# Eight-core decoder kernel: one tile's order and scale arithmetic in the ternary feed-forward part, the order of the last causal products, and products of zeros in six TensorE gaps

## The chip, the cores and the metric

The kernel runs on all 8 cores of one Trainium2 chip. Each core computes 128 rows of the output by itself; the cores exchange nothing. The metric is the device time in microseconds of the slowest core.

## The reference, cut to what matters

The input is x of shape (4, 256, 256) with a context of shape (4, 256, 64). Two layers follow each other, and each adds a part to x and normalises the sum. The change lies in the third part (the ternary feed-forward part of the first layer) and in the fourth (causal attention of the second layer).

```
act_quant(x):    scale = 127 / clip(max|x| per token, 1e-5);  round(x * scale) / scale
weight_quant(w): scale = clip(mean|w|, 1e-5);  clip(round(w / scale), -1, 1) * scale
h_bitlinear(x, w) = act_quant(fwht(x)) @ weight_quant(w).T      # fwht: Walsh-Hadamard rotation

x = norm(x + decayed attention(x))                # 32 heads of 8
x = norm(x + top-k graph of the context)
gate, up = h_bitlinear(x, w_gate), h_bitlinear(x, w_up)         # 256 -> 1024
x = norm(x + h_bitlinear(silu(gate) * up, w_down))              # 1024 -> 256
x = norm(x + causal attention(x) with latent keys and values)   # 16 heads of 16
x = norm(x + cross attention(x, context))         # 32 heads on 8 key heads
x = norm(x + two of eight experts(x))
```

## The kernel before, in words

Each engine has one instruction stream, written out by hand, and semaphores order the engines among each other. An engine works strictly in the order of its stream. The four parts of the program are `layer0` (up to the end of the feed-forward part), `causal`, `cross_attention` and `experts`. A core holds two tiles of 128 tokens, called a = 0 and 1; of the arrays of 1024 hidden values it treats two halves of 512.

In the feed-forward part a tile goes through these steps:

- TensorE rotates the tile (`rotate`). VectorE's `quantise(a)` takes the largest magnitude of each token (L1003) and makes from it the factor for rounding (`s[:, 3]`) and the factor by which ScalarE's Silu multiplies (`s[:, 4]`); it signals both by `am1`. ScalarE's `rounded(a)` (L737) waits for that, TensorE turns the rounded values, ScalarE brings them to bf16.
- VectorE makes the weights ternary, half by half: `ternary_gate`, `ternary_up`, `ternary_down`, all at L1055. TensorE's `gate_up(a, half)` multiplies by one half of the gate weights (L554) and then by one half of the up weights (L558).
- ScalarE's `gate(a, half)` (L741) applies Silu, VectorE's `hidden(a, half)` (L1017) multiplies by the up product. In ScalarE's stream `rounded(1)` stands ahead of `gate(0, 1)`.
- Two levels of additions on VectorE (`sums(a, level)`, L814, two instructions each) and of subtractions on GpSimd (L814 too) begin the rotation of the 1024 values. For tile 1 a third level (`last_butterfly`, L819) waits until all eight additions and all eight subtractions are done. TensorE finishes the rotation (`turn_hidden`, `rotate_hidden`).
- VectorE's `quantise_hidden(a)` (L1027 to L1037) finds the second scale in a chain of tiny operations, each waiting for the one before through `link`. ScalarE rounds (L756), TensorE turns (`turn_hidden_rounded`, L604), and `down(a)` (L615) multiplies by the down weights. `down(0)` waits for `ternary_down(1)`, which VectorE runs after both scale chains.

The causal part starts with transposes of the context (L1136), waits for the late weights, and then for the first tile's normalised tokens: `turn(0)` (L1144), `latents(0)` (L1150), then keys and values from the latents (L1165). Its end is, for two pairs of head groups: the products' copy on VectorE (L1390), `turn_values` (L1280), a division on VectorE, `turn_back` (L1285), a copy on ScalarE, `project` (L1289).

`warm_up(M, at, n)` (L189) issues n products of a tile of zeros, 128x128 by 128x512 in bf16, into a PSUM bank whose content nobody needs. Some stand in the stream before the change too.

Of the kernel before, what the change touches and what calls it, by code (L numbers as in the profile page):

```python
# [37 lines left out]
EPS = 1e-5  # L38
# [11 lines left out]
ALU = mybir.AluOpType  # L50
# [64 lines left out]
def link(eng, tally, ins):  # L115

    eng.wait_ge(tally.sem, tally.inc(ins))
# [177 lines left out]
def layer0(M):  # L295
    nc, inp = M.nc, M.inp
# [94 lines left out]
    def tensor(pe):  # L391
# [186 lines left out]
        def rotate_hidden(a):  # L578

            if a:  # L580
                for half in range(2):
                    pe.wait_ge(hT_sb, 2 * a + half + 1)
                    for j in range(HJ):
                        last = nc.tensor.matmul(hbank(a, half)[:, j * P:(j + 1) * P], HT[a][:, half * HJ + j, :], M.HAD[:, 0:P],
                                                start=True, stop=True)
                    last.then_inc(h2, 1)
                return
            pe.wait_ge(hT_sb, 2)
            for j in range(HJ):
                out = hbank(a, j // 2)[:, (j % 2) * S:(j % 2 + 1) * S]  # L590
                nc.tensor.matmul(out, HT[a][:, j, :], M.HAD[:, 0:2 * P], start=True, stop=False)
                last = nc.tensor.matmul(out, HT[a][:, HJ + j, :], M.HAD[:, P:3 * P], start=False, stop=True)
                if j % 2:
                    last.then_inc(h2, 1)

        def turn_hidden_rounded(a):
            for half in range(2):
                if a and half:
                    pe.wait_ge(r2_1, 1)
                else:  # L600
                    pe.wait_ge(r2_0, 2 * a + half + 1)
                for j in range(HJ):
                    at = (half * HJ + j) * P
                    last = nc.tensor.transpose(hbank(a, half)[:, j * P:(j + 1) * P], R2[a][:, at:at + P], M.IDF)  # L604
                last.then_inc(r2T, 1)

        def down(a):
            pe.wait_ge(tern_d, 2)
            for j in range(FJ):
                if j % HJ == 0:  # L610
                    if a and j:
                        pe.wait_ge(q2T_1, 1)
                    else:
                        pe.wait_ge(q2T_0, 2 * a + j // HJ + 1)
                last = nc.tensor.matmul(xbank(a)[:, 0:D], Q2T[a][:, j, :], M.TDT[:, j if a else j // 2 + HJ * (j % 2), :],  # L615
                                        start=j == 0, stop=j == FJ - 1)
            last.then_inc(dn, 1)
# [19 lines left out]
        rotate_hidden(0)  # L637
        turn_hidden(1)
        rotate_hidden(1)
        turn_hidden_rounded(0)  # L640
        turn_hidden_rounded(1)
        down(0)
        down(1)

    def scalar(act):
# [87 lines left out]
                                 bias=-MAGIC).then_inc(q1T, 1)  # L733

        def rounded(a):
            act.wait_ge(am1, a + 1)
            nc.scalar.activation(R1[a][:, :], xbank(a)[:, D:2 * D], ACT.Identity, bias=M.MAG, scale=SC[a][:, 3:4]).then_inc(r1, 1)  # L737

        def gate(a, half):
            act.wait_ge(gu, 4 * a + 2 * half + 1)  # L740
            nc.scalar.activation(T[a][:, half * HF:(half + 1) * HF], bank(M, half), ACT.Silu,  # L741
                                 scale=SC[a][:, 4:5]).then_inc(tanhd, 1)
# [175 lines left out]
    def vector(dve):  # L918
# [80 lines left out]
        def quantise(a):  # L999
            s = SC[a]  # L1000
            y = xbank(a)[:, D:2 * D]
            dve.wait_ge(yh, a + 1)
            link(dve, t, nc.vector.tensor_reduce(s[:, 0:1], y, AX.X, ALU.max, apply_absolute_value=True))  # L1003
            link(dve, t, nc.vector.tensor_scalar(s[:, 1:2], s[:, 0:1], 1.0 / 16, EPS, ALU.mult, ALU.max))
            link(dve, t, nc.vector.reciprocal(s[:, 2:3], s[:, 1:2]))
            nc.vector.tensor_scalar(s[:, 4:5], s[:, 1:2], M.SW[:, 0:1], 1.0 / 127, ALU.mult, ALU.mult)
            nc.vector.tensor_scalar(s[:, 3:4], s[:, 2:3], 127.0 / 16, None, ALU.mult).then_inc(am1, 1)

        def hidden_scale(a):
            s = SC[a]  # L1010
            link(dve, t, nc.vector.tensor_scalar(s[:, 6:7], s[:, 1:2], M.SW[:, 1:2], 1.0 / 127, ALU.mult, ALU.mult))

        def hidden(a, half):
            cols = slice(half * HF, (half + 1) * HF)
            dve.wait_ge(tanhd, 2 * a + half + 1)
            dve.wait_ge(gu, 4 * a + 2 * half + 2)
            nc.vector.tensor_tensor(HA_[a][:, cols], T[a][:, cols], bank(M, 2 + half), ALU.mult).then_inc(hg, 1)  # L1017
# [5 lines left out]
        def quantise_hidden(a):  # L1023
            s = SC[a]
            for half in range(2):
                dve.wait_ge(h2, 2 * a + half + 1)
                last = nc.vector.tensor_reduce(s[:, 12 + half:13 + half], hbank(a, half), AX.X, ALU.max, apply_absolute_value=True)  # L1027
            link(dve, t, last)
            link(dve, t, nc.vector.tensor_tensor(s[:, 7:8], s[:, 12:13], s[:, 13:14], ALU.max))
            link(dve, t, nc.vector.tensor_scalar(s[:, 8:9], s[:, 7:8], s[:, 6:7], 1.0 / 32, ALU.mult, ALU.mult))  # L1030
            link(dve, t, nc.vector.tensor_scalar(s[:, 8:9], s[:, 8:9], EPS, None, ALU.max))
            link(dve, t, nc.vector.reciprocal(s[:, 9:10], s[:, 8:9]))
            nc.vector.tensor_scalar(s[:, 10:11], s[:, 9:10], s[:, 6:7], 127.0 / 32, ALU.mult, ALU.mult).then_inc(am2, 1)
            if a:
                dve.wait_ge(am2, a + 1)
                nc.vector.tensor_scalar(R2[a][:, HF:FF], hbank(a, 1), s[:, 10:11], M.MAG, ALU.mult, ALU.add).then_inc(r2_1, 1)
            link(dve, t, nc.vector.tensor_scalar(s[:, 11:12], s[:, 8:9], M.SW[:, 2:3], 1.0 / 127, ALU.mult, ALU.mult))  # L1037

        def quantised_hidden(a):
            dve.wait_ge(r2T, 2 * a + 2)  # L1040
# [19 lines left out]
        def ternary_up(half):  # L1060
            ternary(1, M.TUT[:, :, half * HF:(half + 1) * HF], columns(half), signs_up, half + 1, tern_up)
# [9 lines left out]
        hidden_scale(0)  # L1071
        ternary_gate(1)
        hidden(0, 0)
        quantise(1)
        ternary_up(1)
        hidden(0, 1)
        hidden_scale(1)
        sums(0, 0)
        hidden(1, 0)
        sums(0, 1)  # L1080
        hidden(1, 1)
        sums(1, 0)
        ternary_down(0)
# [17 lines left out]
def causal(M):  # L1101
# [28 lines left out]
    def tensor(pe):  # L1130
# [3 lines left out]
        for j in range(KV // 2):  # L1134
            for kt in range(TPS):
                last = nc.tensor.transpose(bank(M, 3).bitcast(BF16)[:, (j * TPS + kt) * P:(j * TPS + kt + 1) * P],  # L1136
                                           M.CS[:, kt, 2 * j:2 * j + 2, :, :].rearrange("p h s d -> p (h s d)"), M.IDB[:, :])
        last.then_inc(cT, 1)
        pe.wait_ge(M.late_loaded, 16 * 8)

        def turn(i):
# [42 lines left out]
            last.then_inc(mx, 1)  # L1184

        turn(0)
        latents(0)
        warm_up(M, 5, 1)
        pe.wait_ge(lat_sb, 1)
        keys(0, 0)  # L1190
        keys(0, 1)
# [104 lines left out]
        pe.wait_ge(ex, 8)  # L1296
        weigh(1, (2, 3))
        turn_back(0)
        project(0)
        warm_up(M, 5, 1)  # L1300
        turn_values(1)
        warm_up(M, 5, 2)
        turn_back(1)
        warm_up(M, 5, 1)
        project(1)
# [508 lines left out]
```

## Time and profile before

| | |
|---|---|
| median of 3 runs | 144.94 us (144.93 to 145.34) |
| the profiled execution's own time | 144.74 us |
| its span on the slowest core, core 3 | 143.0 us |
| around the span | 1.74 us |
| spans of the 8 cores | 139.8 to 143.0 us |
| TensorE, VectorE, ScalarE, GpSimd busy in the span | 83%, 63%, 50%, 33% |

The span runs from a core's first to its last instruction. Times inside it count from its start. A row of the timeline view has the start, the time taken, the engine, the line, the operation, what it writes and reads, how many instructions are merged in it, and in brackets how long the engine stood idle before and what ended that. A row of the windows view has the stretch, its length, the busy time of TensorE, its weight loads, VectorE, ScalarE and GpSimd with the instructions in it, and last the granted clock, the DMA share and GB/s. The slowest core alone sets the metric. The granted clock is a share of TensorE's full speed: 1.00 is 2.4 GHz, 0.50 is 1.2 GHz, and a value between them is a mean over a stretch that held both.

### The profile page before, as it was taken

What the parts mean: (1) busy time and instruction counts of PE and PEld (TensorE: products, weight loads), DVE (VectorE), ACT (ScalarE), POOL (GpSimd) and SP (SyncE); (2) the same over time, 40 slices, a digit from 0 to 9 for tenths busy, and PEclk for the clock granted to TensorE, in tenths of its full rate; (3) what the DMA queues carried; (4) which work ended last, traced back from release to release, by engine and by line L of the source; (5) the groups of instructions that cost most, each with busy time, mean ns of one, the idle gap of its engine ahead of it and who ended that gap; (6) DMA issues with size and microseconds to landing.
All of it is one profiled execution on the core that took longest, in us unless ns stands there. A gap on an engine that the chain in (4) does not pass through costs nothing.

```text
span 143.0 us, 2604 instructions; the slowest of 8 cores (139.8 to 143.0 us)
## 1 busy us (share of the span) xinstructions
PE 119.4 (83%) x1005; PEld 71.9 (50%) x1005; DVE 89.9 (63%) x233; ACT 71.0 (50%) x120; POOL 46.8 (33%) x94
## 2 busy tenths in 40 slices
PE   6998998897969577985589999889769978999960
PEld 2464545484536226774466856744435533453640
DVE  0039999977979789999530177224898620756531
ACT  3034999867987593165524313610257776023410
POOL 6034899942540187850260000003830000110002
PEclk9999999999999999999955999999999999999999
DMA  3999989998000000000000000000000000000001
GB/s 91 249 307 316 322 304 320 284 325 321 39 0 5 0 2 0 0 0 0 0 5 0 0 0 5 0 0 7 0 0 0 5 0 0 0 5 0 0 0 37
DMA packets 2972, 10.54 MB, mean 74 GB/s; under 512 B 592, under 2 KB 1168, under 8 KB 2320
## 3 DMA queue, kind: packets, MB, share of 16 engines
q1 hardware_dynamic: 2816, 9.85, 21.7%
q10 hardware_dynamic: 144, 0.52, 1.4%
q8 instruction: 8, 0.13, 0.4%
q14 instruction: 4, 0.03, 0.1%
HBM read 10.24 MB, written 0.13 MB: 73 GB/s over the span
## 4 chain that ended last, share of the span: by engine, by line
PE 54%; DVE 22%; ACT 13%; issue 6%; POOL 3%; POOLq 0%; ACTq 0%; DVEq 0%
PE PS L1655 5%; PE PS L435 4%; PE PS L395 4%; PE PS L189 4%; PE PS L1485 3%; PE PS L1670 2%; PE PS L1475 2%; DVE STEPS L814 2%; PE PS L400 2%; DVE TDT L1055 2%; ACT STEPS L675 2%; PE PS L1165 2%; PE PS L407 2%; ACT STEPS L1548 2%; PE PS L1176 2%
## 5 line engine op out<-in xcount | busy, mean ns | idle before, releaser
L189 PE MATMUL PS<-WARM 128*128 128x512 bf16 x58 | 15.1, 384 | 0.0
L675 ACT ACTIVATE STEPS<-PS,FRONT 128x1024 f32<-128x1024 f32 x12 | 13.0, 1119 | 2.7 <-PE PS L435 2.7
L174 POOL TENSOR_SCALAR e_RS<-e_AG 128x1 f32<-128x1 f32 x2 | 0.6, 304 | 33.4 <-DVE e_AG L163 33.4
L1574 DVE TENSOR_REDUCE x_NM<-PS 128x4 f32<-128x1024 f32 x8 | 9.6, 1220 | 1.8 <-PE PS L1475 1.8
L814 POOL TENSOR_TENSOR STEPS<-STEPS 128x256 f32<-128x256 f32 x8 | 7.2, 912 | 8.2 <-DVE STEPS L1017 7.7
L1548 ACT ACTIVATE STEPS<-PS 128x512 f32<-128x512 f32 x16 | 8.6, 598 | 2.4 <-PE PS L1485 2.0
L849 POOL TENSOR_SCALAR_AFFINE_SELECT STEPS<-STEPS 128x1024 f32<-128x1024 f32 x8 | 8.6, 1093 | 2.1 <-ACT STEPS L675 2.1
L189 PEld LDWEIGHTS PS<-WARM 128*128 128x128 bf16 x58 | 5.7, 100 | 5.1 <-issue 0.2
L174 POOL TENSOR_SCALAR c_RS<-c_AG 128x1 f32<-128x1 f32 x1 | 0.2, 221 | 23.9 <-DVE c_AG L163 23.9
L435 PE MATMUL PS<-QM,QK 32*128 32x512 f32 x48 | 6.8, 639 | 1.1 <-ACT STEPS L675 0.7
L1655 PE MATMUL PS<-GU,STEPS 128*128 128x512 f32 x16 | 7.4, 598 | 0.0
L1485 PE MATMUL PS<-STEPS,KX 128*128 128x512 bf16 x16 | 5.2, 383 | 1.9 <-ACT STEPS L1555 0.7
L954 DVE MAX8 M<-TK 128x8 f32<-128x256 f32 x18 | 6.7, 416 | 0.0
L1372 DVE TENSOR_REDUCE NMP<-PS 128x4 f32<-128x1024 f32 x4 | 4.8, 1222 | 2.9 <-PE PS L1182 2.9
L958 DVE MATCH_REPLACE8 TK<-M,TK 128x256 f32<-128x256 f32 x16 | 6.5, 413 | 0.0
L395 PE MATMUL PS<-WARM 128*128 128x512 bf16 x12 | 5.3, 632 | 1.2 <-DVE WARM L920 1.2
L448 PE MATMUL PS<-STEPS,VM 128*32 128x128 f32 x192 | 6.3, 275 | 0.0
L448 PEld LDWEIGHTS PS<-STEPS,VM 128*32 128x32 f32 x192 | 4.9, 109 | 2.2 <-ACT VM L666 0.8
L922 DVE COPY QG<-PS 64x512 f32<-64x512 f32 x1 | 0.7, 683 | 8.4 <-PE PS L416 8.4
L1494 PE MATMUL PS<-STEPS,VX 128*32 128x128 f32 x128 | 5.6, 280 | 0.3
L1540 ACT COPY STEPS<-PS 128x512 bf16<-128x512 bf16 x4 | 2.2, 588 | 6.4 <-PE PS L1466 6.3
L814 DVE TENSOR_TENSOR STEPS<-STEPS 128x256 f32<-128x256 f32 x8 | 5.1, 678 | 0.0
(266 smaller groups left out, 288.6 us busy)
## 6 DMA issues: line engine op xcount, KB each, us to landing
GU<-in_GU SPq DMA_DIRECT2D x1, 2048.0 KB, 16.8
RAW<-in_gate SPq DMA_DIRECT2D x1, 1024.0 KB, 10.8
RAW<-in_up SPq DMA_DIRECT2D x1, 1024.0 KB, 13.8
RAW<-in_down SPq DMA_DIRECT2D x1, 1024.0 KB, 16.4
DN<-in_DN SPq DMA_DIRECT2D x1, 1024.0 KB, 18.2
CST<-in_const SPq DMA_DIRECT2D x1, 549.0 KB, 17.0
FRONT<-in_xq ACTq DMA_DIRECT2D x1, 512.0 KB, 5.1
FRONT<-in_Wvg SPq DMA_DIRECT2D x1, 512.0 KB, 7.7
```

Source lines behind the costliest of these rows:

```text
L189: M.nc.tensor.matmul(bank(M, at), M.WARM[:, 0:P], M.WARM[:, :], start=True, stop=True)
L395: nc.tensor.matmul(bank(M, 0), M.WARM[:, 0:P], M.WARM[:, :], start=True, stop=True)
L435: nc.tensor.matmul(bank(M, 2 * (s % 3) + g % 2), KT[rows, o, kt * P:(kt + 1) * P], QM[rows, :, o, qt * P:(qt + 1) * P], start=True, stop=T ...
L448: last = nc.tensor.matmul(bank(M, 6 + qt)[32 * i:32 * i + 32, chunk * P:(chunk + 1) * P], VM[:, kt, V_AT[m] + chunk, i, :], PR[:, s, g % 2 ...
L675: nc.scalar.activation(PR[:, s, :, :, :].rearrange("p g i q -> p (g i q)"), bank(M, 2 * (s % 3), 2), ACT.Exp, bias=bias, scale=0.125).then ...
L814: nc_eng.tensor_tensor(halves(dst, half * HF, HF, h)[which], lo, hi, op).then_inc(done, 1)
L849: nc.gpsimd.affine_select(out=v, in_=v, compare_op=ALU.is_ge, fill=0.0, base=0, pattern=[[0, 2 * I0], [1, P]], channel_multiplier=-1).then ...
L954: done[i] = t.inc(nc.vector.max(M8[:, i, :], TK[:, i, :] if k else SIM[:, i, :]))
L1485: nc.tensor.matmul(bank(M, second_bank(n, kt)), KX[:, half, j, kt * P:(kt + 1) * P], Q2[:, j, :, :].rearrange("p g q -> p (g q)"), start=T ...
L1548: nc.scalar.activation(PR[n % 3][:, kt, :, :].rearrange("p g q -> p (g q)"), bank(M, second_bank(n, kt)), ACT.Exp, scale=DX ** -0.5).then_ ...
L1574: nc.vector.tensor_reduce(NM[:, n // 2 * 2 * GX + n % 2:(n // 2 + 1) * 2 * GX:2], bank(M, 2 * (n % 2), 2).rearrange("p (g k) -> p g k", g=GX),
L1655: last = nc.tensor.matmul(bank(M, 2 + b), XT[:, c, :], M.GU[:, c, 4 * FI * b:4 * FI * (b + 1)], start=c == 0, stop=c == CH - 1)
```

## The change

In VectorE's stream `ternary_up(1)` moves in front of `quantise(1)`, and `sums(0, 1)` in front of `hidden(1, 0)`. `quantise` reaches the rounding factor by one operation less, and signals each of its two results by itself. `quantise_hidden` loses one operation of its chain. At the end of the causal part `turn_values(1)` moves in front of `project(0)`, and the three products of zeros that stood around it leave. Products of zeros are added in six places: 2, 5 and 1 around the two `turn_hidden_rounded`, 6 behind the context's transposes, 3 behind `turn(0)`, and 2 where there was 1 behind `latents(0)`.

```diff
@@ layer0, tensor
         rotate_hidden(1)
+        warm_up(M, 2, 2)
         turn_hidden_rounded(0)
+        warm_up(M, 2, 5)
         turn_hidden_rounded(1)
+        warm_up(M, 2, 1)
         down(0)
         down(1)
@@ layer0, scalar
         def rounded(a):
-            act.wait_ge(am1, a + 1)
+            act.wait_ge(am1, 2 * a + 1)
...
         def gate(a, half):
+            act.wait_ge(am1, 2 * a + 2)
             act.wait_ge(gu, 4 * a + 2 * half + 1)
@@ layer0, vector, quantise(a)
-            link(dve, t, nc.vector.tensor_scalar(s[:, 1:2], s[:, 0:1], 1.0 / 16, EPS, ALU.mult, ALU.max))
-            link(dve, t, nc.vector.reciprocal(s[:, 2:3], s[:, 1:2]))
-            nc.vector.tensor_scalar(s[:, 4:5], s[:, 1:2], M.SW[:, 0:1], 1.0 / 127, ALU.mult, ALU.mult)
-            nc.vector.tensor_scalar(s[:, 3:4], s[:, 2:3], 127.0 / 16, None, ALU.mult).then_inc(am1, 1)
+            link(dve, t, nc.vector.tensor_scalar(s[:, 1:2], s[:, 0:1], 1.0 / 127, EPS * 16 / 127, ALU.mult, ALU.max))
+            nc.vector.reciprocal(s[:, 3:4], s[:, 1:2]).then_inc(am1, 1)
+            nc.vector.tensor_scalar(s[:, 4:5], s[:, 1:2], M.SW[:, 0:1], 1.0 / 16, ALU.mult, ALU.mult).then_inc(am1, 1)
@@ layer0, vector, quantise_hidden(a)
-            link(dve, t, nc.vector.tensor_scalar(s[:, 8:9], s[:, 7:8], s[:, 6:7], 1.0 / 32, ALU.mult, ALU.mult))
-            link(dve, t, nc.vector.tensor_scalar(s[:, 8:9], s[:, 8:9], EPS, None, ALU.max))
+            link(dve, t, nc.vector.tensor_scalar(s[:, 8:9], s[:, 7:8], s[:, 6:7], EPS / 127, ALU.mult, ALU.max))
@@ layer0, vector
         hidden(0, 0)
+        ternary_up(1)
         quantise(1)
-        ternary_up(1)
         hidden(0, 1)
         hidden_scale(1)
         sums(0, 0)
+        sums(0, 1)
         hidden(1, 0)
-        sums(0, 1)
         hidden(1, 1)
@@ causal, tensor
         last.then_inc(cT, 1)
+        warm_up(M, 5, 6)
         pe.wait_ge(M.late_loaded, 16 * 8)
...
         turn(0)
+        warm_up(M, 5, 3)
         latents(0)
-        warm_up(M, 5, 1)
+        warm_up(M, 5, 2)
...
         turn_back(0)
+        turn_values(1)
         project(0)
-        warm_up(M, 5, 1)
-        turn_values(1)
-        warm_up(M, 5, 2)
         turn_back(1)
         warm_up(M, 5, 1)
         project(1)
```

Constants of three more scale operations change with it, at the same number of operations.

## Rows read from the trace of the kernel before

**Rows 1.** The page's first line.

```profile
span 143.0 us, 2604 instructions; the slowest of 8 cores (139.8 to 143.0 us)
```

**Rows 2.** Windows view, 66 to 78 us, of cores 0, 1 and 3.

```profile
72.00:78.00 6.00, 6.00 (x35) 4.66 (x35) 0.73 (x2) 2.26 (x6) 0.88 (x2) 0.72 0.00 0
...
72.00:78.00 6.00, 5.65 (x41) 4.45 (x40) 1.24 (x2) 2.47 (x7) 1.49 (x3) 1.00 0.00 0
...
66.00:72.00 6.00, 3.64 (x34) 2.84 (x32) 4.30 (x9) 3.10 (x5) 0.79 (x2) 0.99 0.01 3
72.00:78.00 6.00, 5.86 (x23) 4.26 (x24) 0.80 (x1) 1.95 (x6) 2.20 (x4) 0.50 0.00 0
```

**Rows 3.** Timeline, `turn(0)` and VectorE's last instruction, core 1 then core 3.

```profile
70.18 0.41 PE L1144 MATMUL PS<-FRONT,X 128*128 128x128 f32 x2 [1.45 <-DVE X L181]
...
137.19 0.41 DVE L1754 TENSOR_SCALAR STEPS<-STEPS,e_AG,e_RS 128x256 f32<-128x256 f32 x1 [0.99 <-POOL e_RS L175]
...
71.06 0.41 PE L1144 MATMUL PS<-FRONT,X 128*128 128x128 f32 x2 [1.44 <-DVE X L181]
...
140.46 0.41 DVE L1754 TENSOR_SCALAR STEPS<-STEPS,e_AG,e_RS 128x256 f32<-128x256 f32 x1 [0.99 <-POOL e_RS L175]
```

**Rows 4.** Timeline view, VectorE, ScalarE and GpSimd on core 3, 44 to 58 us.

```profile
44.36 1.28 DVE L1055 SCALAR_TENSOR_TENSOR TGT<-RAW,HALVES,QM 128x1024 bf16<-128x1024 f32 x1
45.56 0.68 DVE L1017 TENSOR_TENSOR STEPS<-STEPS,PS 128x512 f32<-128x512 f32 x1
...
46.80 0.16 DVE L1005 RECIPROCAL f_SC<-f_SC 128x1 f32<-128x1 f32 x1
...
47.13 0.14 DVE L1007 TENSOR_SCALAR f_SC<-f_SC 128x1 f32<-128x1 f32 x1
...
47.77 0.68 ACT L741 ACTIVATE STEPS<-PS,f_SC 128x512 f32<-128x512 f32 x1
...
49.23 0.69 DVE L1017 TENSOR_TENSOR STEPS<-STEPS,PS 128x512 f32<-128x512 f32 x1 [0.77 <-PE PS L558]
...
50.00 0.73 POOL L814 TENSOR_TENSOR STEPS<-STEPS 128x256 f32<-128x256 f32 x1 [2.96 <-DVE STEPS L1017]
...
50.08 1.26 DVE L814 TENSOR_TENSOR STEPS<-STEPS 128x256 f32<-128x256 f32 x2
...
51.96 0.69 DVE L1017 TENSOR_TENSOR STEPS<-STEPS,PS 128x512 f32<-128x512 f32 x1 [0.62 <-ACT STEPS L741]
...
55.57 1.74 DVE L1055 SCALAR_TENSOR_TENSOR TDT<-RAW,HALVES,QK 128x1024 bf16<-128x1024 f32 x1
56.20 1.70 POOL L814 TENSOR_TENSOR STEPS<-STEPS 128x256 f32<-128x256 f32 x1
```

**Rows 5.** Timeline view, TensorE on core 3, 61 to 100 us: gaps and zero products.

```profile
63.26 1.33 PE L604 MATMUL PS<-FRONT,STEPS 128*128 128x128 f32 x8 [0.51 <-ACT STEPS L756]
65.78 1.09 PE L604 MATMUL PS<-FRONT,STEPS 128*128 128x128 f32 x8 [1.19 <-ACT STEPS L756]
67.25 1.92 PE L615 MATMUL PS<-TDT,STEPS 128*128 128x256 bf16 x16 [0.38 <-DVE TDT L1055]
...
72.14 1.22 PE L1150 MATMUL PS<-RAW,WCT 128*128 128x128 f32 x4 [0.68 <-ACT RAW L1328]
...
97.13 3.19 PE L189 MATMUL PS<-WARM 128*128 128x512 bf16 x14
```

**Rows 6.** Timeline view, two neighbours of the scale chain on core 3.

```profile
61.79 0.15 DVE L1031 TENSOR_SCALAR f_SC<-f_SC 128x1 f32<-128x1 f32 x1
61.97 0.16 DVE L1032 RECIPROCAL f_SC<-f_SC 128x1 f32<-128x1 f32 x1
```

**Rows 7.** Timeline view, the causal part's end on core 3.

```profile
93.58 0.42 DVE L1390 COPY RAW<-PS 128x256 f32<-128x256 f32 x1 [0.63 <-PE PS L1252]
...
94.15 0.70 PE L1289 MATMUL PS<-WO,RAW 128*128 128x256 f32 x2 [0.36 <-ACT RAW L1351]
...
94.90 0.38 PE L1280 MATMUL PS<-FRONT,RAW 128*128 128x128 f32 x2
```

More of the change, by code:

```diff
@@ L1003, in quantise @@
             link(dve, t, nc.vector.tensor_reduce(s[:, 0:1], y, AX.X, ALU.max, apply_absolute_value=True))
-            link(dve, t, nc.vector.tensor_scalar(s[:, 1:2], s[:, 0:1], 1.0 / 16, EPS, ALU.mult, ALU.max))
-            link(dve, t, nc.vector.reciprocal(s[:, 2:3], s[:, 1:2]))
-            nc.vector.tensor_scalar(s[:, 4:5], s[:, 1:2], M.SW[:, 0:1], 1.0 / 127, ALU.mult, ALU.mult)
-            nc.vector.tensor_scalar(s[:, 3:4], s[:, 2:3], 127.0 / 16, None, ALU.mult).then_inc(am1, 1)
+            link(dve, t, nc.vector.tensor_scalar(s[:, 1:2], s[:, 0:1], 1.0 / 127, EPS * 16 / 127, ALU.mult, ALU.max))
+            nc.vector.reciprocal(s[:, 3:4], s[:, 1:2]).then_inc(am1, 1)
+            nc.vector.tensor_scalar(s[:, 4:5], s[:, 1:2], M.SW[:, 0:1], 1.0 / 16, ALU.mult, ALU.mult).then_inc(am1, 1)
         def hidden_scale(a):
             s = SC[a]
-            link(dve, t, nc.vector.tensor_scalar(s[:, 6:7], s[:, 1:2], M.SW[:, 1:2], 1.0 / 127, ALU.mult, ALU.mult))
+            link(dve, t, nc.vector.tensor_scalar(s[:, 6:7], s[:, 1:2], M.SW[:, 1:2], 1.0 / (16 * 32 * 127), ALU.mult, ALU.mult))
         def hidden(a, half):
@@ L1029, in quantise_hidden @@
             link(dve, t, nc.vector.tensor_tensor(s[:, 7:8], s[:, 12:13], s[:, 13:14], ALU.max))
-            link(dve, t, nc.vector.tensor_scalar(s[:, 8:9], s[:, 7:8], s[:, 6:7], 1.0 / 32, ALU.mult, ALU.mult))
-            link(dve, t, nc.vector.tensor_scalar(s[:, 8:9], s[:, 8:9], EPS, None, ALU.max))
+            link(dve, t, nc.vector.tensor_scalar(s[:, 8:9], s[:, 7:8], s[:, 6:7], EPS / 127, ALU.mult, ALU.max))
             link(dve, t, nc.vector.reciprocal(s[:, 9:10], s[:, 8:9]))
-            nc.vector.tensor_scalar(s[:, 10:11], s[:, 9:10], s[:, 6:7], 127.0 / 32, ALU.mult, ALU.mult).then_inc(am2, 1)
+            nc.vector.tensor_scalar(s[:, 10:11], s[:, 9:10], s[:, 6:7], 127.0, ALU.mult, ALU.mult).then_inc(am2, 1)
             if a:
@@ L1036, in quantise_hidden @@
                 nc.vector.tensor_scalar(R2[a][:, HF:FF], hbank(a, 1), s[:, 10:11], M.MAG, ALU.mult, ALU.add).then_inc(r2_1, 1)
-            link(dve, t, nc.vector.tensor_scalar(s[:, 11:12], s[:, 8:9], M.SW[:, 2:3], 1.0 / 127, ALU.mult, ALU.mult))
+            link(dve, t, nc.vector.tensor_scalar(s[:, 11:12], s[:, 8:9], M.SW[:, 2:3], None, ALU.mult))
         def quantised_hidden(a):
```

## The prediction

> **What bounds the kernel now.** I read the page's first line first: the slowest core takes 143.0 us and the fastest 139.8 [rows 1], although all run the same program. So the first question is what the slowest core has that the others lack. The windows view answers it. Between 72 and 78 us core 3 has TensorE at a granted clock of 0.50, that is 1.2 GHz all the time; core 0 shows 0.72, full speed (2.4 GHz) for part of it; core 1 shows 1.00 [rows 2]. In the six microseconds ahead TensorE on core 3 was busy 3.64 of 6.00 at a clock of 0.99 [rows 2]: the fall came behind a stretch with many gaps.
>
> The timeline prices it. From `turn(0)` to VectorE's last instruction core 1 takes 137.19 - 70.18 = 67.01 us, core 3 takes 140.46 - 71.06 = 69.40 us [rows 3]. The same work at full clock is 2.39 us shorter. Core 0's mean of 0.72 over 6 us means (1 - 0.72) x 6 / 0.5 = 3.4 us at 1.2 GHz, about half of what core 3 stood there; I price such a short fall at half, 1.2 us (an estimate from these rows).
>
> Core 3 is slowest for a second reason: it reaches `turn(0)` 0.88 us after core 1 [rows 3]. That is history of the earlier stages and the change does not touch it. Core 3 without its fall would still be last, at 140.6 us.
>
> Next I read the feed-forward part in the timeline for the engine that waits least. It is VectorE. It has two pauses: 0.77 us before `hidden(0, 1)`, ended by TensorE's up product, and 0.62 us before `hidden(1, 0)`, ended by ScalarE's Silu [rows 4]. After 51.96 it runs on without one to the scale chains, and `down(0)` on TensorE waits for VectorE's last ternary half, 0.38 us [rows 5]. So here what shortens VectorE's stream shortens the kernel; TensorE's gaps are cover.
>
> **The change, part by part.** All eight cores run these streams, so what shortens core 3's shortens the others' too, the clock apart. The sum is made against the profiled execution, 144.74 us; the median of the runs shown is 144.94, 0.2 more, which I add at the end.
>
> *Ternary up half ahead of the second scale.* Such a half takes 1.28 us, the next start is 1.20 behind its own (44.36 to 45.56) [rows 4]. So `quantise(1)` starts 1.20 later. Its signal comes earlier inside the chain: now at the end of L1007, 47.13 + 0.14 = 47.27; then at the end of the reciprocal, 46.80 + 0.16 = 46.96, so 0.31 less [rows 4]. `rounded(1)` is 0.89 later, and `gate(0, 1)` is queued behind it in ScalarE's stream: 47.77 + 0.89 = 48.66, done at 49.34. The up product comes earlier, but `hidden(0, 1)` needs both, and starts at about 49.39, not 49.23: 0.16 late. The wait that TensorE's product ended becomes a wait for Silu. The first tile's shorter chain is worth nothing: VectorE's next work there waits for GpSimd's root, not for the chain.
>
> *First tile's sums together.* The second pair of additions needs only the first pair and GpSimd's subtractions, so it fills the 0.62 us pause [rows 4]. Before, `hidden(1, 0)` started as its Silu ended, at 51.96; after, it comes behind both pairs of additions at about 52.6, when that Silu is done. Gain 0.62, less the 0.16: 0.46 us. Bounds: behind it `ternary_down(0)` takes 1.74 us against the 1.28 of its kind, beside a subtraction of GpSimd that takes 1.70 against 0.73 [rows 4]. If the overlap vanished, 0.46 more would come back; if two subtractions were stretched to 1.70 instead of one, GpSimd's last would end about when it does now, the last butterfly would wait for it, and the gain would be 0. I take the middle, as both start in the same order as before.
>
> Here the Trainium skill has a rule that speaks against the order (SBUF — State Buffer, Who interferes with whom): a VectorE instruction with two SBUF inputs and a reading GpSimd instruction exclude each other for the whole instruction. By it four additions in a row would hold the subtractions back, which is the second rival's course and time. The trace disagrees for this pair: one subtraction runs 50.00 to 50.73 while two additions from 50.08 take 1.26 us together, 0.63 each [rows 4].
>
> *Shorter second scale.* One operation leaves each chain, 61.97 - 61.79 = 0.18 us from start to start [rows 6], on VectorE, twice: 0.36 us. Both chains lie ahead of `ternary_down(1)`, for which `down(0)` waits.
>
> *Zero products.* Fourteen take 3.19 us [rows 5]: at most 0.23 each, 0.22 with the last one's tail taken off. Two (0.43) stand in a gap of 0.51 that the shorter chain makes 0.33: `turn_hidden_rounded(0)` is 0.10 late, but what it feeds on ScalarE waits for the second chain anyway. Five (1.08) stand in 1.19, less 0.18 for the second chain and 0.10 for the late start, some 0.17 over; one more (0.22) stands in 0.38 before `down(0)`. Together these two end 0.01 behind `ternary_down(1)`. Six (1.30) stand before `turn(0)`, where the gap is 1.44 [rows 3]; three (0.65) before `latents(0)`, where it is 0.68 [rows 5]; two where one stood, under ScalarE's copy of the latents, which like the copy before it should leave about 0.6. So all are covered by waits for VectorE, GpSimd and ScalarE. With the margins this thin I charge 0.05 us. Bounds: 0, as a product of zeros makes nothing earlier by itself, and 0.3 if each margin is missed by 0.05. Without the cover all 18 net added ones would cost 3.9 us.
>
> *What they fill.* Between 63.26 and 72.14 five of those gaps sum to 0.51 + 1.19 + 0.38 + 1.44 + 0.68 = 4.20 us of idle TensorE [rows 3, 5]; after the change some 0.5 us is left. Core 1 held full clock in a stretch with 5.65 of 6.00 busy [rows 2]. I expect no fall: 2.39 us on core 3.
>
> *Causal tail.* `turn_values(1)` needs VectorE's copy, done at 93.58 + 0.42 = 94.00, but stands behind `project(0)` and a zero product and starts at 94.90. Put first, it starts at about 94.04, 0.86 us earlier [rows 7]. `project(0)` (0.70 us [rows 7]) then runs beside the division on VectorE. What leaves, three zero products, is cover taken away; I see too little idle time there to expect a fall. Bounds: 0.65 if `project(0)` holds `turn_back(1)` up, 0.9.
>
> Sum: 144.74 - 2.39 - 0.46 - 0.36 - 0.86 + 0.05 = 140.72; with the 0.2 of the median **140.9 us**. Its own range is 140.2 (overlap gone, no cost) to 141.6.
>
> **The rivals.**
>
> 1. *A short fall is left on a late core*, in the same place or in the thinner tail. For: cores 0, 1 and 3 run the same stream and lost three different amounts [rows 2], so small shifts in time decide, and the change shifts everything behind it by up to 2 us. Against: the gaps that went ahead of the falls are filled. 140.9 + 1.2 = 142.1 us.
> 2. *The order gains nothing*: GpSimd's subtractions end late, or `hidden(0, 1)` slips further. For: 1.70 and 1.74 [rows 4]. Against: the additions and the subtraction at 50 us. 140.9 + 0.46 = 141.4 us.
> 3. *The clock is not the products' doing*: core 3 falls as before. 140.9 + 2.4 = 143.3 us.
> 4. *Slower:* the fall comes ahead of the zero products, which then take twice as long and outlast their gaps. At 0.43 us each, five take 2.15 against about 1.0 (1.1 over), six 2.6 against 1.44 (1.15), three 1.3 against 0.68 (0.6), and three single ones 0.6. With the fall itself 143.3 + 3.4 = 146.7 us. It decides once more than 1.6 us is outlasted, so if the fall comes before the six. Against: core 3 stood at 0.99 until 72 us even with the gaps empty [rows 2].
>
> **Chances.** Forecast 0.68, rival 1 0.13, rival 2 0.11, rival 3 0.04, rival 4 0.04. What this kernel's measurement can tell from no change is about 0.3%, 0.43 us. All but rival 4 lie below 144.5: faster 0.95, same 0.01, slower 0.04. The range from 140.2 to 142.2 holds the forecast and rivals 1 and 2, with some of their spread outside.
>
> **What would show it.** Granted clock 1.00 on all cores from 66 to 81 us; the spans of the cores closer together; no VectorE pause before `hidden(1, 0)`, and the one before `hidden(0, 1)` ended by L741, 1.0 us or more; `turn_values(1)` ahead of `project(0)` and the division 0.86 us nearer to the copy. From `turn(0)` to the end about 66.2 us on every core. I would be wrong if a clock under 1.00 shows anywhere before the experts' end, if TensorE's waits before `down(0)` or `turn(0)` are gone and the released engine stands idle, or if the last butterfly waits for GpSimd.

## The result and the profile after

The changed kernel takes 141.32 us (median of 4 runs, 141.26 to 141.92) against 144.94 us (median of 4, 144.87 to 145.34). The ratio is 0.9752, with a 95% interval of 0.9714 to 0.9791. The forecast was 140.9 us in a range of 140.2 to 142.2: the gain was forecast as 4.0 us and is 3.6. The profiled execution of the changed kernel is the slowest of its four, 141.92 us; the other three lie between 141.26 and 141.37. In some executions of any of these kernels a whole die runs at a lower clock, and the ratios and intervals leave out runs marked for that, by a rule that also leaves out any run over 1.5% above the fastest of its kernel; medians and ranges are of all runs.

The first line of the page and three cores from the view of the cores:

```profile
span 140.2 us, 2625 instructions; the slowest of 8 cores (138.5 to 140.2 us)
```

```profile
core 3: 138.8 us, clock 0.997
core 4: 140.2 us, clock 0.993
core 5: 140.0 us, clock 0.992
```

The slowest core is now core 4. Two rows of the windows view of core 4 and, behind them, two of core 3 show the stretches in which core 3 had fallen to half clock before [rows 2]; the granted clock is third from the end.

```profile
66.00:72.00 6.00, 5.60 (x41) 3.53 (x41) 3.73 (x9) 2.87 (x4) 1.20 (x4) 1.00 0.01 3
72.00:78.00 6.00, 5.80 (x42) 4.33 (x41) 1.23 (x2) 2.46 (x7) 1.80 (x3) 1.00 0.00 0
...
66.00:72.00 6.00, 5.83 (x42) 3.65 (x42) 3.31 (x9) 2.65 (x4) 1.93 (x5) 1.00 0.01 3
72.00:78.00 6.00, 5.79 (x44) 4.65 (x48) 0.91 (x2) 2.32 (x7) 1.06 (x2) 1.00 0.00 0
```

TensorE was busy 3.64 of the 6 us before 72; now it is busy 5.83 on the same core, and the clock stays at 1.00, 2.4 GHz. The gaps alone do not say which core falls: in the kernel before, core 1 (windows view, below) and cores 2 and 7 were busy 3.50 to 3.52 us in the same stretch, and stayed at 1.00.

```profile
66.00:72.00 6.00, 3.52 (x31) 2.76 (x31) 3.42 (x9) 2.56 (x4) 1.51 (x4) 1.00 0.01 3
```

The instruction streams are the same on all cores, so the time between two landmarks is the same to 0.02 us wherever the clock is. Seven landmarks from the timeline of every core, with their starts subtracted, give this table, which the experiments use too (cores at full clock, in us):

| from, to | before | changed | forecast of the difference | measured |
|---|---|---|---|---|
| first `hidden` product to first reduction of the second scale | 14.47 | 14.59 | -0.46 | +0.12 |
| that reduction to `down(0)` | 7.22 | 6.84 | -0.36 | -0.38 |
| `down(0)` to `turn(0)` | 3.81 | 3.81 | 0 to +0.3, taken 0.05 | 0.00 |
| `turn(0)` to the causal part's first copy of products | 18.04 (core 3: 20.40; cores 0, 4, 5 and 6: 19.16 to 19.20) | 18.05 | -2.39 on core 3 | -2.35 |
| that copy to the causal part's last sum | 5.86 | 5.08 | -0.86 | -0.78 |
| from there to VectorE's last instruction | 43.11 | 43.12 | 0 | 0.00 |

The feed-forward part on core 3 of the changed kernel, in the timeline view:

```profile
44.51 0.68 DVE L1020 TENSOR_TENSOR STEPS<-STEPS,PS 128x512 f32<-128x512 f32 x1
...
45.11 1.28 DVE L1057 SCALAR_TENSOR_TENSOR TUT<-RAW,HALVES,QM 128x1024 bf16<-128x1024 f32 x1
45.27 1.70 POOL L818 TENSOR_TENSOR STEPS<-STEPS 128x256 f32<-128x256 f32 x1 [3.76 <-DVE STEPS L1020]
...
47.61 0.68 ACT L745 ACTIVATE STEPS<-PS,f_SC 128x512 f32<-128x512 f32 x1
...
48.32 0.69 DVE L1020 TENSOR_TENSOR STEPS<-STEPS,PS 128x512 f32<-128x512 f32 x1 [1.10 <-ACT STEPS L745]
...
49.17 3.00 DVE L818 TENSOR_TENSOR STEPS<-STEPS 128x256 f32<-128x256 f32 x4
...
52.09 1.27 DVE L1020 TENSOR_TENSOR STEPS<-STEPS,PS 128x512 f32<-128x512 f32 x2
```

The 0.62 us pause is gone, as forecast, and the pause before `hidden(0, 1)` is now 1.10 us and ended by Silu, as forecast. But the four additions in a row take 3.00 us, not the 2.5 that a merged row of 1.26 for two led me to expect [rows 4].

Zero products in their gaps, TensorE on core 3 (timeline view): of the rows that follow one only `down(0)` (L615) still shows a wait, 0.17 us, and it is for VectorE's ternary half as before; `turn(0)` at 69.76 keeps its 3.81 us behind `down(0)`.

```profile
64.47 1.09 PE L604 MATMUL PS<-FRONT,STEPS 128*128 128x128 f32 x8
...
65.95 1.92 PE L615 MATMUL PS<-TDT,STEPS 128*128 128x256 bf16 x16 [0.17 <-DVE TDT L1057]
...
68.15 1.46 PE L189 MATMUL PS<-WARM 128*128 128x512 bf16 x6
...
69.76 0.41 PE L1147 MATMUL PS<-FRONT,X 128*128 128x128 f32 x2
```

The causal part's end on core 3 (timeline view), which answers to [rows 7]:

```profile
89.93 0.42 DVE L1392 COPY RAW<-PS 128x256 f32<-128x256 f32 x1 [0.63 <-PE PS L1256]
...
90.41 0.44 PE L1284 MATMUL PS<-FRONT,RAW 128*128 128x128 f32 x2 [0.27 <-DVE RAW L1392]
90.68 0.60 PE L1293 MATMUL PS<-WO,RAW 128*128 128x256 f32 x2
```

`turn_values(1)` starts 0.48 us behind the start of the copy, not 1.32: 0.84 earlier, of which 0.78 arrive at the last sum.

One thing is new. On cores 4 and 5 the experts' last products ran at a granted clock of 0.81. The windows view of core 4, one microsecond of it, and the timeline view of cores 0 and 4 for the same eight products:

```profile
132.00:133.00 1.00, 1.00 (x7) 0.81 (x6) 0.26 (x1) 0.00 (x0) 0.00 (x0) 0.81 0.00 0
```

```profile
132.62 1.89 PE L1672 MATMUL PS<-DN,STEPS 128*128 128x256 f32 x8
...
132.91 2.25 PE L1672 MATMUL PS<-DN,STEPS 128*128 128x256 f32 x8
```

From the experts' first transpose to the last VectorE instruction cores 4 and 5 take 15.93 us, the six others 15.31 or 15.32. That difference of 0.61 us is as large as the 0.6 by which this execution lies above the other three.

### The profile page after: what moved, and what is told of

Read it like the earlier page. It is cut to its first block, busy times and chain, and to the rows that moved or that the text cites. A ratio compares the mean times of both kernels' runs of the same rounds, so it can differ in the third digit from the quotient of the medians.

```text
span 140.2 us, 2625 instructions; the slowest of 8 cores (138.5 to 140.2 us)
## 1 busy us (share of the span) xinstructions
PE 118.9 (85%) x1011; PEld 71.0 (51%) x1020; DVE 89.8 (64%) x229; ACT 70.6 (50%) x120; POOL 47.9 (34%) x94
## 4 chain that ended last, share of the span: by engine, by line
PE 49%; DVE 25%; ACT 11%; issue 9%; POOL 3%; POOLq 0%; another core or an unknown queue 0%; ACTq 0%; DVEq 0%
PE PS L1657 5%; PE PS L435 4%; PE PS L189 4%; PE PS L395 4%; PE PS L1672 3%; ACT STEPS L1550 3%; DVE x_NM L1576 2%; DVE STEPS L818 2%; PE PS L1487 2%; DVE TDT L1057 2%; ACT STEPS L678 2%; PE PS L407 2%; PE PS L400 2%; DVE ST L160 2%; POOL RS L175 2%
## 5 line engine op out<-in xcount | busy, mean ns | idle before, releaser
L189 PE MATMUL PS<-WARM 128*128 128x512 bf16 x68 | 17.6, 379 | 0.2
L818 POOL TENSOR_TENSOR STEPS<-STEPS 128x256 f32<-128x256 f32 x8 | 8.3, 1052 | 7.2 <-DVE STEPS L1020 6.8
L189 PEld LDWEIGHTS PS<-WARM 128*128 128x128 bf16 x73 | 7.0, 99 | 6.0 <-issue 0.2
L1487 PE MATMUL PS<-STEPS,KX 128*128 128x512 bf16 x13 | 4.3, 383 | 2.8 <-ACT STEPS L1550 1.1
L395 PE MATMUL PS<-WARM 128*128 128x512 bf16 x12 | 5.3, 631 | 1.2 <-DVE WARM L924 1.2
L818 DVE TENSOR_TENSOR STEPS<-STEPS 128x256 f32<-128x256 f32 x8 | 5.7, 761 | 0.0
```

Source lines behind the costliest of these rows:

```text
L189: M.nc.tensor.matmul(bank(M, at), M.WARM[:, 0:P], M.WARM[:, :], start=True, stop=True)
L395: nc.tensor.matmul(bank(M, 0), M.WARM[:, 0:P], M.WARM[:, :], start=True, stop=True)
L818: nc_eng.tensor_tensor(halves(dst, half * HF, HF, h)[which], lo, hi, op).then_inc(done, 1)
L1487: nc.tensor.matmul(bank(M, second_bank(n, kt)), KX[:, half, j, kt * P:(kt + 1) * P], Q2[:, j, :, :].rearrange("p g q -> p (g q)"), start=T ...
```

## The experiments

All are compared by the landmarks; where a stretch is named, it is one of the table's. "First stretch" is the one from the first `hidden` product to the first reduction of the second scale.

**The changed kernel without the added zero products.**

```diff
-        warm_up(M, 2, 2)
...
-        warm_up(M, 2, 5)
...
-        warm_up(M, 2, 1)
...
-        warm_up(M, 5, 6)
...
-        warm_up(M, 5, 3)
         latents(0)
-        warm_up(M, 5, 2)
+        warm_up(M, 5, 1)
```

> The changed kernel with the 18 added products of zeros taken out again, everything else of the change kept. If the zero products are what keeps the clock up: one or two half-clock stretches come back behind the first turn on some cores, and the time goes from 141.3 to about 143.5 (one 2.4 us stretch on the slowest core), at least to 142.5 with a short one. If the clock recovered only because the other parts of the change moved the work in time, the clock stays at 1.00 there and the time stays within 0.4 of 141.3. TensorE's step from the scale chain to the first turn stays as in the changed kernel within 0.1 us, as the zero products cost nothing there.

Measured: 143.79 us (median of 10 runs, 142.62 to 144.34), ratio to before 0.9945 (0.9894 to 0.9997). In the profiled execution cores 0 and 6 fell. The windows view of core 0:

```profile
66.00:72.00 6.00, 3.50 (x32) 2.70 (x30) 3.88 (x9) 2.98 (x4) 1.05 (x4) 0.96 0.01 3
72.00:78.00 6.00, 6.00 (x24) 4.34 (x25) 0.80 (x1) 1.95 (x6) 1.94 (x3) 0.50 0.00 0
```

These two take 20.46 and 20.40 us from `turn(0)` to the copy, the six others 18.03 to 18.05, although they had the same gaps (TensorE busy 3.49 to 3.71 of the same 6 us). From the first product to `turn(0)` all cores take 25.23 to 25.26, as the changed kernel does. So the zero products cost nothing on the path. They are worth 2.35 to 2.41 us on a core that falls for long, and 2.5 of the 3.6 by the medians.

**The kernel before with the added zero products alone** (the same lines put in, nothing else).

> The kernel before with the 18 added products of zeros and nothing else of the change. If they are the largest term: no half-clock stretch behind the first turn, the slowest core loses its 2.4 us, 144.9 becomes 142.6 (142.2 to 143.0), and the interval from the first Silu product to the first turn is unchanged at 25.5 us or up to 0.1 longer. If the clock falls anyway the time is 144.9 or more, up to 1.5 more where the zero products outlast their gaps at half clock.

Measured: 143.37 us (median of 10, 142.51 to 154.42), ratio 0.9922 (0.9861 to 0.9983). The seven runs that the ratio counts lie between 142.51 and 143.65 with a median of 142.96, at the upper end of the 142.2 to 143.0 that were expected. No core fell behind the first turn: 18.04 or 18.05 on all eight, and 25.48 to 25.51 to `turn(0)`. The profiled execution, 143.65, is above 142.6 because cores 6 and 7 met the 0.81 clock in the experts' part: 16.69 and 16.77 us there against 15.31. Core 7, windows view:

```profile
130.00:136.00 6.00, 6.00 (x24) 4.18 (x23) 2.06 (x6) 1.84 (x5) 0.00 (x0) 0.81 0.00 0
```

That is one profiled execution; how often it happens in the others, and so what it adds to the median, is not shown.

**Both moves on VectorE undone.**

```diff
         hidden(0, 0)
-        ternary_up(1)
         quantise(1)
+        ternary_up(1)
...
         sums(0, 0)
-        sums(0, 1)
         hidden(1, 0)
+        sums(0, 1)
         hidden(1, 1)
```

> The changed kernel with VectorE's old order in both places (scale of tile 1 ahead of the ternary up half, first tile's second sums behind the product of tile 1). My prediction says the new order is worth 0.46 us, so this would be 141.8 and the stretch from the first product of the feed-forward part to the last scale reductions longer by 0.46. The trace of the changed kernel says the opposite: that stretch was 14.59 us on core 3 against 14.47 before, so with the old order it should be 14.47 again and the time 141.2, the same as the changed kernel within what can be measured.

Measured: 141.45 us (median of 4, 140.78 to 142.29), not to be told from the changed kernel. The stretches tell more. The first stretch is 14.27 us, 0.32 shorter than in the changed kernel and 0.20 shorter than before. So two terms hid in the +0.12: tile 1's shorter first scale is worth 0.20 (the forecast gave it nothing outside the reordering), and the two moves together cost 0.32.

**The sums' move alone** (the ternary half behind the scale again).

> The changed kernel with the scale of tile 1 ahead of the ternary up half again; the first tile's sums stay together. Measured from the first product of the feed-forward part to the first reduction of the second scale: 14.59 us in the changed kernel, 14.27 with both old orders. If filling VectorE's pause of 0.62 us is a gain as I predicted, this gives 14.27 - 0.62 = 13.65. If the four additions in a row collide with GpSimd's subtractions on shared SBUF reads (they took 3.00 us in the changed kernel, not 4 x 0.63), the pause is paid back: 14.25, and the four additions take 3.0 us again.

Measured: one run, 141.23 us; first stretch 14.25 to 14.27 on all cores. The pause is filled and paid back to 0.02 us, and the four additions show it again (core 3, timeline view):

```profile
49.96 2.99 DVE L818 TENSOR_TENSOR STEPS<-STEPS 128x256 f32<-128x256 f32 x4
```

**The ternary half's move alone** (the sums in their old place).

> The changed kernel with the second sums of the first tile behind the product of tile 1 again; the ternary up half stays ahead of the scale. Same stretch as before. If the early up half only moves the wait from TensorE's up product to ScalarE's Silu, which is queued behind the rounding: the product of the second half starts 3.81 behind the first, the pause before the product of tile 1 shrinks from 0.62 to about 0.4, and the stretch is 14.39 us, 0.11 longer than with both old orders. If the early up half were a gain, it would be under 14.2.

Measured: one run, 141.40 us; `hidden(0, 1)` 3.81 us behind the first product, a pause of 0.39 us before `hidden(1, 0)`, first stretch 14.52 or 14.53. The pause is as expected, the stretch is 0.14 longer than expected. One more pair of additions is stretched: 1.42 us, where it was 1.28. So of the 0.32 the early ternary half costs 0.25 by itself (14.52 against 14.27), and with it in place the sums' move costs another 0.07 (14.59), where it should have gained.

**GpSimd writes zeros in place of its eight subtractions.** These subtractions are left out; their tiles hold zeros, so what the kernel computes is not the reference.

```diff
-        nc_eng.tensor_tensor(halves(dst, half * HF, HF, h)[which], lo, hi, op).then_inc(done, 1)
+        if op is ALU.subtract:
+            nc_eng.memset(halves(dst, half * HF, HF, h)[which], 0.0).then_inc(done, 1)
+            return
+        nc_eng.tensor_tensor(halves(dst, half * HF, HF, h)[which], lo, hi, op).then_inc(done, 1)
```

> The changed kernel with zeros written by GpSimd in place of its eight subtractions of the first two levels, so those eight subtractions are left out: GpSimd writes the same tiles and signals the same, but reads nothing there. If shared SBUF reads stretch VectorE: the four additions in a row take 2.52 us instead of 3.00, the next two 1.28 instead of 1.43, the ternary down half 1.28 instead of 1.74, and the stretch is 14.59 - 1.09 = 13.50 us. If something else stretches them (VectorE's own writes, the weights' layout), they keep their times and the stretch stays at 14.6.

Measured: one run, 140.15 us. The line's own view, for core 3 of before, of the changed kernel and of this one, in this order (minimum, median and maximum in ns):

```profile
L814 DVE TENSOR_TENSOR STEPS<-STEPS x8: 413/674/948, 50.1 to 58.1; 128x256 f32<-128x256 f32 x8
```

```profile
L818 POOL TENSOR_TENSOR STEPS<-STEPS x8: 727/904/1704, 45.3 to 55.3; 128x256 f32<-128x256 f32 x8
L818 DVE TENSOR_TENSOR STEPS<-STEPS x8: 410/935/947, 49.2 to 57.2; 128x256 f32<-128x256 f32 x8
```

```profile
L821 DVE TENSOR_TENSOR STEPS<-STEPS x8: 416/418/424, 49.4 to 54.5; 128x256 f32<-128x256 f32 x8
...
52.96 1.28 DVE L1060 SCALAR_TENSOR_TENSOR TDT<-RAW,HALVES,QK 128x1024 bf16<-128x1024 f32 x1
```

Here is the cause. Without subtractions an addition takes 0.42 us, every one, and the ternary half 1.28. With them an addition that starts while a subtraction is under way takes up to 0.95, 0.52 more. It does not share, it waits: on core 3, four additions of the kernel before and six of the changed one start while a subtraction is under way, and all ten, also one that takes only 0.57 us, end 0.28 us behind the end of that subtraction. The trace of before showed this too, once the pair that the prediction read as 1.26 us for two is taken apart (core 3, timeline view, 50.0 to 50.9 us; the second addition takes 0.41):

```profile
50.00 0.73 POOL L814 TENSOR_TENSOR STEPS<-STEPS 128x256 f32<-128x256 f32 x1 [2.96 <-DVE STEPS L1017]
...
50.08 0.93 DVE L814 TENSOR_TENSOR STEPS<-STEPS 128x256 f32<-128x256 f32 x1
```

My expectation for this run was still too mild, as I had not yet looked at single durations: four additions take 1.43 us, not 2.52, and the first stretch is 11.64 on seven cores, not 13.50 (12.53 on core 2). VectorE is then so early that it waits 0.7 us for TensorE's rotation, and `down(0)` comes 20.14 behind the first product instead of 21.43.

The Trainium skill (SBUF — State Buffer, Who interferes with whom) has it that a VectorE instruction with two SBUF inputs contends with a GpSimd instruction that reads SBUF, and that this is an exclusive lock. The trace agrees, with the 0.42 and 0.94 us above; the prediction had said that it disagrees.

**Silu of the second half ahead of the rounding of tile 1, on ScalarE.**

```diff
-        rounded(1)
         gate(0, 1)
+        rounded(1)
```

> The changed kernel with the Silu of tile 0's second half ahead of the rounding of tile 1 in ScalarE's stream. In the changed kernel VectorE stood idle 1.10 us before the product of that half, released by this Silu, which was queued behind the rounding; its gate product had been ready 2 us before. If the queue is what ate the gain of the early up half: the product starts when the scale of tile 1 and the up product are done, about 2.65 us behind the first product instead of 3.81, and everything after it on VectorE comes 0.8 to 1.1 us earlier, 141.3 becomes 140.3. If GpSimd's subtractions set the pace through the shared SBUF reads, less than 0.4 us comes through and the last butterfly waits for GpSimd.

Measured: 140.26 us (median of 4, 140.21 to 140.81), ratio to before 0.9708 (0.9619 to 0.9798). `hidden(0, 1)` starts 2.65 us behind the first product, the first stretch is 13.42 to 13.44 on seven cores. Core 3, timeline view:

```profile
46.43 0.69 ACT L745 ACTIVATE STEPS<-PS,f_SC 128x512 f32<-128x512 f32 x1 [0.45 <-PE PS L554]
...
47.95 0.69 DVE L1020 TENSOR_TENSOR STEPS<-STEPS,PS 128x512 f32<-128x512 f32 x1
```

The pause of 1.10 us before `hidden(0, 1)` is gone and 1.16 us arrive. The queue on ScalarE was what kept the early up half from paying. On core 6 the clock fell to half at about 49 us and the stretch is 14.11.

**The same with the sums in their old place.**

> The variant with Silu of the second half ahead of the rounding, with the old place of the first tile's second sums. If the sums' order pays only where VectorE would otherwise wait: the product of tile 1 now waits for ScalarE until about 6.3 us behind the first product, so the stretch is about 14.4 us against 13.42 with the sums together, which makes the sums' order worth about 1.0 us here while it is worth nothing in the changed kernel. If the sums' order is worth nothing anywhere: 13.4.

Measured: one run, 142.67 us; first stretch 14.37 or 14.38. VectorE waits 1.55 us for Silu before the product of tile 1 (core 3, timeline view):

```profile
51.70 0.69 DVE L1020 TENSOR_TENSOR STEPS<-STEPS,PS 128x512 f32<-128x512 f32 x1 [1.55 <-ACT STEPS L745]
```

So the sums' move is worth 0.95 us here, where it costs 0.07 in the changed kernel. The time itself is high because core 1 took 1.38 us longer between the reduction and `down(0)`, at half clock for most of 56 to 60 us.

**Only the later zero products** (without the 2, 5 and 1), **and only the earlier ones** (without the 6 and 3, and with 1 behind the latents).

> The changed kernel without the 2, 5 and 1 zero products around the turns of the rounded hidden values, so only the 6, 3 and 2 at the start of the causal part are kept. Without any of the added ones 2 of 8 cores fell to half clock behind the first turn in the profiled execution and the median was 143.8 us. If the gaps right ahead of the fall decide, no core falls there and the time is the changed kernel's, 141.3. If the earlier gaps count as much, cores still fall: above 142.5.

> The complement: the 2, 5 and 1 zero products around the turns of the rounded hidden values are kept, the 6 and 3 at the start of the causal part are left out and behind the latents 1 stands again. If the gaps right ahead of the fall decide, this is like the kernel without any of them: falls on some cores, 143 to 144 us. If any filling is enough: 141.3.

Measured: 141.28 us (median of 4, 140.83 to 141.46) with the later ones and no fall behind the turn on any core; 143.95 us (median of 4, 143.65 to 144.01) with the earlier ones, where cores 4 and 7 fell (20.49 and 19.19 us from `turn(0)` to the copy). Core 4 with the earlier ones, then core 3 with the later ones, windows view:

```profile
66.00:72.00 6.00, 3.72 (x33) 2.76 (x32) 3.94 (x9) 2.98 (x4) 1.01 (x3) 0.97 0.01 3
```

```profile
66.00:72.00 6.00, 5.44 (x41) 3.60 (x41) 3.54 (x9) 2.68 (x4) 1.39 (x4) 1.00 0.01 3
```

The gaps right ahead of the fall decide; the first eight zero products do nothing that can be measured. The other runs agree: in each of the four with the earlier ones the slowest core has a span of 141.9 to 142.3 us at a mean clock of 0.969 or 0.970, in each of the four with the later ones 139.1 to 139.7 at 1.00.

There is a second place where cores fall. Core 2 with the later zero products, windows view:

```profile
48.00:54.00 6.00, 5.50 (x21) 2.46 (x20) 5.96 (x10) 5.15 (x9) 4.06 (x6) 0.72 0.00 1
```

Such a fall, to half clock from about 48.5 to 52 us, shows on one core (here on three) in eight of the ten profiled executions with the early ternary half, and on none of the 32 cores in the four with the old order, so it seems to come with that move, though the profiled execution of the changed kernel itself has none. In this kernel it costs nothing: the first stretch of the fallen cores is the 14.58 or 14.59 us of the others. In three variants whose first stretch is shorter, 13.44 us or less on the other cores, it costs 0.8 to 0.9 us up to `turn(0)`: on core 6 with Silu first, core 2 without subtractions and core 3 of the variant that follows.

**All subtractions on VectorE, with Silu first.**

```diff
                 butterflies(dve, nc.vector, ALU.add, 0, a, half, level, added)
+                butterflies(dve, nc.vector, ALU.subtract, 1, a, half, level, subbed)
```

GpSimd's nine subtractions go, and VectorE's last one takes 512 columns instead of 256.

> The variant with Silu ahead of the rounding (140.26 us), and all subtractions of the three levels on VectorE instead of GpSimd. With zeros written in place of the subtractions each of the eight additions took 0.42 us; in the changed kernel their median was 0.94, so an addition that meets a subtraction waits 0.52 for it. If that exclusion is the cause: 8 additions and 8 subtractions at 0.34 from start to start take 5.6 us of VectorE, where the eight additions alone took 5.7, the ternary down half falls from 1.74 to 1.28, the last level from 1.49 to about 1.25 from start to start, and the first scale reduction comes at about 12.7 us behind the first product instead of 13.42, the time 139.6. If the doubled work outweighs the waits it saves, the reduction comes at 13.4 or later and the time is 140.3 or more.

Measured: 140.15 us (median of 4, 139.97 to 140.31), ratio to before 0.9826 (0.9799 to 0.9852); against the variant with Silu first alone, 140.26, this is no difference that can be told. The two ratios to before, 0.9708 and 0.9826, differ through the runs of before: this one counts two of its seven, 142.48 and 142.77 us, and leaves out four of 144.88 to 145.85 and one of 157.93. The first stretch is 12.81 on seven cores, 0.61 less. Twice the instructions cost VectorE less than the waits did (core 0, the line's own view):

```profile
L816 DVE TENSOR_TENSOR STEPS<-STEPS x16: 416/418/424, 48.5 to 56.1; 128x256 f32<-128x256 f32 x16
```

But `down(0)` comes only 0.13 us earlier, 20.13 against 20.26. VectorE now waits for TensorE's rotation of tile 1 before its second reductions (0.18 us, core 0, timeline view, and the two reductions take 1.52 instead of 1.28):

```profile
60.40 1.52 DVE L1024 TENSOR_REDUCE f_SC<-PS 128x1 f32<-128x512 f32 x2 [0.18 <-PE PS L582]
```

**The last one with 3 zero products more in each of two gaps.** They stand before the second half's up product and before `turn_rounded(1)`.

> The variant with Silu first and all sums on VectorE (140.15 us), with 3 zero products more in each of two gaps of TensorE: before the up product of the second half (gap 0.91 us) and before the turn of tile 1's rounded values (0.71 us). In both variants with Silu first, one core of 8 stood at half clock from about 48.5 to 52.3 us and lost 0.7 to 0.9 us, behind exactly these gaps. If the gaps are the cause: no core falls there, all cores reach the first turn 23.94 us behind the first product or up to 0.1 later, and the time is the same or up to 0.3 less, 139.9 to 140.2, as the falling core was not always the slowest. If the zero products outlast the gaps: later by up to 0.3 us on every core.

Measured: 140.20 us (median of 4, 140.03 to 140.31), ratio to its runs of before 0.9854 (0.9832 to 0.9876). No core fell anywhere ahead of the experts; all eight reach `turn(0)` in 23.94 to 23.96 us, and their spans lie within 137.7 to 138.3. A core that fell at 49 us in the last variant had a mean clock of 0.985, and three of that variant's four runs have such a core; here no core in four runs is under 0.989. So the added products seem to prevent that fall, but the median did not move.

The kernel before ran at 142.13 to 144.95 us on that chip in eight runs: four at 142.13 to 142.56 and four at 144.69 to 144.95. In each of the four long ones the slowest core stood at a mean granted clock of 0.976, as core 3 did in the profiled execution of before; in the four short ones no core is under 0.988. So the kernel before takes the long fall in some executions and not in others, and what the change is worth depends on it: 3.6 us against executions with the fall, and about 1.0 against those without, by the other terms of the table (+0.12 - 0.38 - 0.78 = -1.04; an estimate). The nearest run to that is the variant with only the later zero products: 141.28 us, beside runs of before of 142.48 and 142.77 on its chip.

## Why the prediction was right or wrong

*The clock term held.* Forecast 2.39 us on core 3, measured 2.35 to 2.44 on the four cores that took the long fall (core 3 before; cores 0 and 6 without zero products; core 4 with the earlier ones). The short fall, priced at 1.2, measured 1.12 to 1.16 on five cores. Taking the zero products out brings the falls back; the six and three right ahead of it are enough. That the runs of before all took 144.87 us or more is in part luck: beside the experiments it also ran at 142.1 to 143.4 us, and against such runs the gain would be much smaller. The prediction also said that core 3 without its fall would still be last, at 140.6; cores 5 and 6 spanned 140.8 with their short falls, so this holds only as those leave too.

*The price of the zero products held*: 0.05 was charged, 0.00 to 0.01 measured.

*The second scale held*: -0.36 forecast, -0.38 measured. The tail was mis-sized by a tenth: -0.86 forecast, -0.78 measured. `turn_values(1)` starts 0.02 us later than forecast, and its transposes take 0.44 us instead of 0.38.

*The order on VectorE was wrong*, in sign: -0.46 forecast, +0.12 measured for the stretch, and +0.32 for the two moves once the 0.20 of the shorter first scale is taken apart. The step that failed is the sentence that "the trace disagrees for this pair", with 0.63 us for each of two additions. A merged row of two instructions, 1.26 us, hid one of 0.93 and one of 0.41. Divided by two it looked like an undisturbed duration, and the subtraction beside it, undisturbed at 0.73, had simply come first. On that misreading I set aside the rule of the Trainium skill (SBUF — State Buffer, Who interferes with whom) and gave the second rival only 0.11. Its course is the one that came, and the measured 141.32 us is nearer to its 141.4 than to the forecast's 140.9; on the stretch it came as a loss, where it had said that nothing would be gained. The delay of `hidden(0, 1)` was right: 0.16 forecast, 0.14 measured with the earlier scale already in. What the first scale's shorter chain saves on VectorE itself, 0.20 us in the old order, was left out of the sum.

*The sum.* The measured terms add up to +0.12 - 0.38 - 2.35 - 0.78 = -3.39 us; the medians differ by 3.62. The rest of 0.2 is no more than the start of the feed-forward part varies: its first product came between 44.07 and 45.56 us on the cores of before and between 44.37 and 45.25 on those of the changed kernel. The terms as forecast add up to -4.02, so they were 0.63 too good, and nearly all of it is the order; that the time missed by only 0.4 is in part luck.

*The first rival* (a short fall left on a late core) did not come in the places it named. What came was the 0.81 clock at the very end, on two cores in three of the thirteen profiled executions behind the one of before: 0.61 us, and 1.4 to 1.6 where it came earlier. None of my rivals had it, though the prediction had named a clock under 1.00 ahead of the experts' end as a sign of being wrong. The half clock at 48.5 to 52 us, which seems to come with the early ternary half, was in no rival either.

## What to carry to other kernels

Before a duration is taken from a merged row, look at the minimum and maximum of its line: two instructions of 1.26 us can be one of 0.41 and one that waited 0.52. Where VectorE and GpSimd both read two SBUF tiles, moving VectorE's work together can leave it waiting as long as before (here it cost 0.07 us in the changed kernel, and gained 0.95 only where VectorE would otherwise have stood idle for Silu); taking the work from GpSimd can be cheaper than sharing it. And an operation made earlier pays only as far as the next queue: here a product came a microsecond earlier and a Silu behind an unrelated rounding ate all of it, until the two changed places.

## What the runs showed of the hardware

An addition of 128x256 f32 from SBUF takes 0.42 us on VectorE alone and up to 0.95 when a subtraction of GpSimd that began before it is under way; a subtraction of GpSimd takes 0.73 alone and 1.70 beside a ternary half of VectorE; that half takes 1.28 alone, and 1.74 where a subtraction had begun before it. Writing zeros from GpSimd disturbs none of them.

Ahead of the long falls to 0.50 behind the first turn, TensorE had been busy 3.50 to 3.72 us of 6.00. Nine falls, long and short, came on the 24 cores of the three profiled executions without those added before and behind `turn(0)`; the other 15 cores had the same gaps (3.49 to 3.75 us busy) and did not fall, and what picks the core is not shown. In the eleven profiled executions with the six and three zero products there, no core fell at that place, and the zero products cost nothing on the path.

The granted clock was 0.81 in the experts' part on cores 4 and 5 of the changed kernel, 6 and 7 of the kernel before with zero products, and 4 and 5 of the variant with Silu first, while the other cores of the same die stood at 1.00. The Trainium skill (TensorE: Matmul & The Clock Gate, Part 1: The HAM clock gate) has a state at 13/16 of the clock once three cores of a die run dense products, for the whole die; the size agrees with 0.81, the extent does not, as only two cores of a die showed it in each of these executions.
